# Rule numbers by one-hot products instead of 32 indirect gathers, with the early stages in one block

### What is the reference?

```python
def _L0_tok_ref(token_ids, base_embeddings, rule_transform, token_rules):
    base_embeds = base_embeddings[token_ids]        # 8000 x 64, f32
    rule_indices = token_rules[token_ids]           # 8000 numbers below 100
    rule_matrices = rule_transform[rule_indices]    # 100 x 64 x 64
    return jnp.einsum('bsd,bsde->bse', base_embeds, rule_matrices)
...
h = _L0_tok_ref(x, ...)
h = h + _L0_attn_ref(_layernorm(h), ...)    # attention
h = h + _L0_ffn_ref(_layernorm(h), ...)     # LSTM over 256 steps
h = h + _L1_attn_ref(_layernorm(h), W)      # attention
h = h + _L1_ffn_ref(_layernorm(h), ...)     # 64 experts, two for each token
```

### Which lines change?

The rule table (8000 numbers) is loaded as 125 rows of 64. A token's number is split into a row and a column of that table. TensorE spreads the row numbers over the partitions, VectorE compares them with the partition's number, and TensorE multiplies the one-hot matches with the table; VectorE picks the column by a second one-hot mask, a product and a sum. GpSimd gathers embeddings only. The zeros are written from another buffer, in three stores as soon as it is filled; the load of the matrices waits for them. Some fills move to ScalarE or behind the rule mask. The mask is made in four groups. What was three blocks is one block, with semaphores in place of the block ends: a scatter waits for the routing, the zeros, and its own group of eight gathers. Semaphores of the later norms are shared, which changes none of their work.

```diff
-        constants_and_ids(nc, m, s, ins)
-        gather_and_prepare(nc, m, s, ins)
-        rule_blocks(nc, m, s, ins)
+        tokens(nc, m, s, ins)
...
@ GpSimd (after the constants)
-            for t in range(NT):
-                pool.indirect_dma_start(m.rule_i[:, t:t + 1], None, col(ins["L0_tok_token_rules"]), index).then_inc(rules_got, 16)
+            pool.wait_ge(made, COLUMN)
             for t in range(NT):
-                pool.indirect_dma_start(m.h[:, t, :], None, ins["L0_tok_base_embeddings"], index).then_inc(m.tokens_got, 16)
+                pool.indirect_dma_start(m.h[:, t, :], None, ins["L0_tok_base_embeddings"], index).then_inc(got[t // GROUP], 16)
+            pool.wait_ge(m.zeroed, 3 * 16)
+            pool.wait_ge(routed, 1)
             for t in range(NT):
+                if t % GROUP == 0:
+                    pool.wait_ge(got[t // GROUP], 16 * GROUP)
                 pool.indirect_dma_start(rows_in, index, m.h[:, t, :], None).then_inc(scattered, 16)
@ DMA queue of SyncE
-            sp.wait_ge(rules_got, 16 * NT)
+            sp.wait_ge(m.zeroed, 3 * 16)
             sp.dma_start(m.rules[0:s.C, :, :], ins["L0_tok_rule_transform"].rearrange("r d c -> d r c")).then_inc(m.loaded_rules, 16)
+            sp.wait_ge(scattered, 16 * NT)
+            load_turns(sp, m, turns, x_in, turned)
@ ScalarE
-            act.wait_ge(filled, 1)
-            act.wait_ge(rules_got, 16 * NT)
-            quarters = ...
+            act.dma_start(m.table_i[0:HI, :], ins["L0_tok_token_rules"].rearrange("(h l) -> h l", l=LO)).then_inc(table_in, 16)
+            act.wait_ge(filled, 2)
+            thirds = m.rows_in.ap()[0:s.RULE_ZEROS, :].rearrange("(q p r) c -> q p (r c)", p=P, q=3)
+            for q in range(3):
+                act.dma_start(thirds[q], m.xc[:].rearrange("p t c -> p (t c)")).then_inc(m.zeroed, 16)
+            (ScalarE copies fill the lower half of m.rules, and the ones of m.xseq)
@ TensorE
+            for c in range(chunks):                      # 8 chunks of 4 tiles
+                if c >= SPREAD:
+                    pe.wait_ge(hi_matched, c - SPREAD + 1)
+                for a in range(CHUNK):
+                    t = CHUNK * c + a
+                    ins_ = nc.tensor.matmul(spread_of(c)[:, a * P:(a + 1) * P], m.ident_b[:, t:t + 1].to_broadcast([NT, P]), m.hi_b[:], ...)
+                ins_.then_inc(hi_spread, 1)
...
+            for c in range(chunks):
+                pe.wait_ge(hi_matched, c + 1)
+                for a in range(CHUNK):
+                    t = CHUNK * c + a
+                    ins_ = nc.tensor.matmul(table_rows(t // GROUP)[:, t % GROUP * LO:(t % GROUP + 1) * LO], matches(t), m.table_b[0:HI, :], ...)
+                if c % 2 == 1:
+                    ins_.then_inc(looked_up, 1)
+            for g in range(NT // GROUP):
+                pe.wait_ge(routing.masked, g + 1)
+                count_choices(nc, m, s, routing, range(g * GROUP, (g + 1) * GROUP))
             route_pe(nc, m, s, pe, routing)
             prepare_weights_pe(nc, m, s, pe, prep_done, prep_copied)
@ VectorE
-            nc.vector.memset(m.place[:], 0.0).then_inc(filled, 1)
+            nc.vector.memset(m.xc[:], 0.0).then_inc(filled, 1)
...
+            for c in range(chunks):
+                dve.wait_ge(hi_spread, c + 1)
+                nc.vector.tensor_scalar(matches_of(c), spread_of(c)[0:HI, :], m.row_f[0:HI, 0:1], None, ALU.is_equal).then_inc(hi_matched, 1)
...
+            link(nc.vector.tensor_tensor(m.sq[:], m.lo_col[:].unsqueeze(2).to_broadcast(shape),
+                                         m.iota[:, 0:LO].unsqueeze(1).to_broadcast(shape), ALU.is_equal))
+            for g in range(NT // GROUP):
+                link(nc.vector.tensor_tensor(m.msg[:, t, :], m.sq[:, t, :], table_rows(g)..., ALU.mult))
+                link(nc.vector.tensor_reduce(m.rule_f[:, t], m.msg[:, t, :], AX, ALU.add))
+            for g in range(NT // GROUP):
+                nc.vector.tensor_tensor(mask[:, t, :], m.rule_f[:, t]..., m.iota[:, 0:R]..., ALU.is_equal).then_inc(routing.masked, 1)
+            (17 fills of about 4 us that were ahead of the mask)
             route_dve(nc, m, s, dve, routing)
+            dve.sem_inc(routed, 1)
             prepare_weights_dve(nc, m, s, dve, prep_done, prep_copied)
```

More of the change, by code:

```diff
@@ L31 @@
 WARMERS = 4
+TABLE_ROW = 64
 def col(ap):
@@ L81, in __init__ @@
         self.EXPERTS, _, self.HID = w1.shape
+        assert self.VOCAB % TABLE_ROW == 0 and self.VOCAB // TABLE_ROW <= P and self.RULES <= 256
         assert self.C == 64 and self.L == 2 * P and self.HID == P and self.NT == 32
@@ L150, in __init__ @@
         self.id_col = sb("id_col", [P, NT], I32)
-        self.rule_i = sb("rule_i", [P, NT], I32)
+        self.hi_b = sb("hi_b", [NT, P], BF16)
+        self.lo_col = sb("lo_col", [P, NT])
+        self.row_f = sb("row_f", [P, 1])
+        self.ident_b = sb("ident_b", [NT, NT], BF16)
+        self.table_i = sb("table_i", [P, TABLE_ROW], I32)
+        self.table_b = sb("table_b", [P, TABLE_ROW], BF16)
         self.rule_f = sb("rule_f", [P, NT])
@@ L253, in __init__ @@
         self.step, self.steps = self.sem("vector_step"), 0
+        self.norm_signals = [[self.sem(f"norm{k}_{n}") for n in ("centred", "squared", "summed", "root", "scaled")] for k in range(2)]
         self.zeroed = self.sem("zeroed")
@@ L261, in sem @@
         return self.ctx.enter_context(self.nc.semaphore(name))
[L264 to L306, removed]
 def prepare_weights_pe(nc, m, s, pe, pe_done, cp):
@@ L359, in prepare_weights_dve, with tokens, matches, matches_of @@
     link(nc.vector.tensor_copy(m.wvp[:], bank[6][0:C + 1, 0:C]))
[L362 to L367, removed]
-    routing = Routing(m, s, R, s.RULE_ROWS, s.RULE_BLOCKS, "rule", m.mask[:, 0:NT * R])
+def tokens(nc, m, s, ins):
+    NT, C, R = s.NT, s.C, s.RULES
+    HI, LO = s.VOCAB // TABLE_ROW, TABLE_ROW
+    turns = s.rule_turns
+    ids_in, table_in = m.sem("ids_loaded"), m.sem("rule_table_loaded")
+    built = m.sem("const_built")
+    made, id_turned, hi_spread, hi_matched, looked_up, filled, routed = (
+        m.sem(f"ids_{x}") for x in ("made", "turned", "hi_spread", "hi_matched", "looked_up", "filled", "routed"))
+    CLAMPED, COLUMN, HIGH, SELECTOR, LOW, TABLE = range(1, 7)
+    SQUARES, IDENT, ALL_BUILT = 4, 5, 10
+    got = [m.sem(f"tokens_gathered{g}") for g in range(NT // GROUP)]
+    scattered = m.sem("rule_scattered")
+    x_in = [m.sem(f"rule_x{k}") for k in range(2)]
+    y_out = [m.sem(f"rule_y{k}") for k in range(2)]
+    turned, copied, multiplied, kept = (m.sem(f"rule_{x}") for x in ("turned", "copied", "multiplied", "kept"))
+    prep_done, prep_copied = m.sem("prep_product"), m.sem("prep_copied")
+    rows_in, rows_out = m.rows_in.ap(), m.rows_out.ap()
+    routing = Routing(m, s, R, s.RULE_ROWS, s.RULE_BLOCKS, "rule", m.mask[:, 0:NT * R])
+    CHUNK = 4
+    chunks = NT // CHUNK
+    SPREAD = 3
+    def matches(t):
+        return (m.first, m.second)[t // (NT // 2)][0:HI, t % (NT // 2) * P:(t % (NT // 2) + 1) * P]
+    def matches_of(c):
+        half = (m.first, m.second)[c // (chunks // 2)]
+        return half[0:HI, c % (chunks // 2) * CHUNK * P:(c % (chunks // 2) + 1) * CHUNK * P]
+    def spread_of(c):
+        return m.bank[1 + c % SPREAD]
+    def table_rows(g):
+        return m.bank[4 + g][:, 0:GROUP * LO]
     with nc.Block() as block:
@@ L372, in _ @@
         def _(pool):
+            nc.gpsimd.memset(m.ident[:], 0.0).then_inc(built, 1)
+            nc.gpsimd.memset(m.anti[:], 0.0).then_inc(built, 1)
+            nc.gpsimd.memset(m.upto[:], 1.0).then_inc(built, 1)
+            nc.gpsimd.memset(m.before_b[:], 1.0).then_inc(built, 1)
+            pool.wait_ge(built, SQUARES)
+            for mat, cmp, fill, base, mult, step_ in (
+                    (m.ident, ALU.not_equal, 1.0, 0, 1, -1), (m.anti, ALU.not_equal, 1.0, -(P - 1), 1, 1),
+                    (m.upto, ALU.is_ge, 0.0, 0, -1, 1), (m.before_b, ALU.is_gt, 0.0, 0, -1, 1)):
+                nc.gpsimd.affine_select(out=mat[:], in_=mat[:], compare_op=cmp, fill=fill, base=base,
+                                        pattern=[[step_, P]], channel_multiplier=mult).then_inc(built, 1)
@@ L374, in _ @@
+            nc.gpsimd.iota(m.row_f[:], pattern=[[0, 1]], base=0, channel_multiplier=1,
+                           allow_small_or_imprecise_dtypes=True).then_inc(built, 1)
+            nc.gpsimd.iota(m.iota[:], pattern=[[1, 256]], base=0, channel_multiplier=0,
+                           allow_small_or_imprecise_dtypes=True).then_inc(built, 1)
+            pool.wait_ge(made, COLUMN)
             for t in range(NT):
                 index = bass.IndirectOffsetOnAxis(ap=m.id_col[:, t:t + 1], axis=0)
-                pool.indirect_dma_start(m.rule_i[:, t:t + 1], None, col(ins["L0_tok_token_rules"]), index).then_inc(rules_got, 16)
+                pool.indirect_dma_start(m.h[:, t, :], None, ins["L0_tok_base_embeddings"], index).then_inc(got[t // GROUP], 16)
@@ L377, in _ @@
```

(218 more changed lines are left out.)

1 line of the change is left out of this document (removed).

### What does the profiler show before the change?

The page is one execution under the profiler, slowest core; times in us unless marked ns, Lnnn a source line. Parts: engine busy times, 40 slices in busy tenths (PEclk is TensorE's granted clock), DMA queues, the critical chain, the costliest instruction groups (busy, mean ns, idle before and its releaser), DMA issues. The chain is left out here.

```text
span 1054.2 us, 18206 instructions
## 1 busy us (share of the span) xinstructions
PE 701.3 (67%) x5681; PEld 495.1 (47%) x5686; DVE 546.2 (52%) x1952; ACT 362.6 (34%) x1786; POOL 295.9 (28%) x318
## 2 busy tenths in 40 slices
PE   0051037449934888888888888884896768999900
PEld 0020035328823555555555555552575517899900
DVE  6150112157587555455554555547567864688821
ACT  0000013224534555555555555554453101333300
POOL 6773720274125000000000000000112057735665
PEclk9995569766776999999999999996896555999955
DMA  1195024312100200000000000000500000566612
GB/s 21 44 160 20 26 68 106 73 24 61 31 1 40 101 1 2 1 2 1 2 2 1 2 2 2 1 2 1 82 0 0 1 15 27 142 142 144 141 38 51
DMA packets 105242, 41.59 MB, mean 39 GB/s; under 512 B 94455, under 2 KB 100826, under 8 KB 104922
## 3 DMA queue, kind: packets, MB, share of 16 engines
q1 hardware_dynamic: 59450, 21.11, 8.7%
q0 software_dynamic: 8192, 7.37, 5.2%
q10 hardware_dynamic: 37536, 12.33, 4.7%
HBM read 20.60 MB, written 20.19 MB: 39 GB/s over the span
## 5 line engine op out<-in xcount | busy, mean ns | idle before, releaser
L1126 PE MATMUL bank<-mask,ones_b 128*64 128x512 bf16 x832 | 227.2, 386 | 0.0
L1114 PEld LDWEIGHTS bank<-ring,wh 128*64 128x64 f32 x2048 | 138.4, 137 | 167.1 <-DVE ring L1204 167.1
L1114 PE MATMUL bank<-ring,wh 128*64 128x16 f32 x2048 | 163.3, 212 | 52.9 <-DVE ring L1204 52.9
L819 POOL TENSOR_TENSOR an<-xc,rstd 128x128 f32<-128x128 f32 (+1 forms) x32 | 13.9, 442 | 472.6 <-POOLq L824 400.7
L592 ACT COPY xT<-bank 64x256 f32<-64x256 f32 x148 | 54.4, 368 | 155.2 <-PE bank L583 90.6
L1198 DVE TENSOR_TENSOR terms<-forget,cells 64x16 f32<-64x16 f32 x256 | 43.2, 169 | 101.1 <-ACT forget L1141 101.1
L1141 ACT ACTIVATE forget<-bank 64x16 f32<-64x16 f32 x256 | 45.5, 178 | 136.2 <-PE bank L1114 136.2
L1462 POOL DMA_INDIRECT rows_in<-xc,pos_i x64 | 62.5, 977 | 68.2 <-POOLq L1417 49.0
L1204 DVE TENSOR_TENSOR ring<-emit,tanc 64x16 f32<-64x16 f32 x256 | 43.0, 168 | 72.3 <-ACT tanc L1150 72.3
L1126 PEld LDWEIGHTS bank<-mask,ones_b 128*64 128x64 bf16 x832 | 70.4, 108 | 15.7 <-issue 5.5
L1150 ACT ACTIVATE tanc<-cells 64x16 f32<-64x16 f32 x256 | 55.4, 216 | 43.0 <-DVE cells L1201 43.0
(11 more groups left out here) (230 smaller groups left out, 1349.7 us busy)
## 6 DMA issues: line engine op xcount, KB each, us to landing
xb<-rows_in SPq DMA_DIRECT2D x76, 128.0 KB, 2.2
rows_out<-yb ACTq DMA_DIRECT2D x48, 128.0 KB
rows_in<-place SPq DMA_DIRECT2D x2, 1792.0 KB, 8.6
rows_in<-place ACTq DMA_DIRECT2D x4, 768.0 KB, 11.2
rows_out<-hT ACTq DMA_DIRECT2D x22, 128.0 KB, 2.6
late<-in_L_ffn_W SPq DMA_DIRECT2D x1, 2048.0 KB
late<-in_L_tok_rule_transform SPq DMA_DIRECT2D x1, 1600.0 KB, 26.8
rows_in<-xc,pos_i POOLq DMA_INDIRECT x64, 2.1
```

Source lines behind the costliest of these rows:

```text
L1114: nc.tensor.matmul(gate_sums(q, k), m.wh[:, q * C:(q + 1) * C], m.ring[:, (k - 1) % RING, :], start=False, stop=True, skip_group_check=Tru ...
L1126: nc.tensor.matmul(m.bank[2 * (w % 3)][C:P, :], m.ones_b[:, 0:C], m.mask[:, 0:512], start=True, stop=True, skip_group_check=True)
```

### How long did it take before?

| what | value |
|---|---|
| time, median of 3 runs | 1062.98 us (1062.79 to 1073.92) |
| the profiled execution's own time | 1056.11 us |
| its span, first to last instruction | 1054.2 us |
| busy: TensorE, VectorE, ScalarE, GpSimd | 701.3, 546.2, 362.6, 295.9 us |
| first scatter of embeddings starts | 101.75 us |
| first load of a turn is issued | 143.10 us |
| last ScalarE store of the rule products is issued | 199.69 us |

### What was predicted before the run?

GpSimd's indirect DMAs set the early end; without 32 gathers they end at 48 to 50 us, routing at 49, so scatters start some 52 us sooner than 101.75. 1063 less 52 gives 1011 us, between 1001 and 1021.

### What happened to the run time?

| what | before | after |
|---|---|---|
| time, median | 1063.1 us (1062.79 to 1073.92, 4 runs) | 1019.54 us (1018.27 to 1033.57, 4 runs) |
| the profiled execution's own time | 1056.11 us | 1018.40 us |
| first scatter of embeddings | 101.75 us | 47.90 us |
| first load of a turn | 143.10 us | 89.27 us |
| last ScalarE store of the rule products | 199.69 us | 145.61 us |

What follows compares the result with a forecast made beforehand.

Steps and rivals of the forecast that it cites:

- GpSimd's row of indirect DMAs: Embedding gathers on GpSimd, before the scatters: from about 5 us, 32 times 1.25 us, plus 3 to 5, ending at 48 to 50.
- Late landings: Gathers before the scatters: their median lag of 10.4 us no longer matters, since the first scatters need only the first group.
- The lookup: Rule numbers on VectorE: about 10,000 columns, an estimated 11 us from about 6 us, some 3 us of TensorE waits, ready at 20.
- The places: End of the routing, the rival path to GpSimd's gathers: finished at 49 us, both paths meeting near 50.
- the routing, copied from before at 21.4 us: From mask to places: 24.8 us before, less a 3.4 us wait for zeros; 21.4 more after moved fills at 28.
- The strongest way to end slower: VectorE's lookup holds every GpSimd gather at 4.04 us plus 0.30: end at 144 us, kernel about 1105; slower by over 1%: 0.02.
- The 3 to 5 us allowed for this: Embedding gathers on GpSimd: extra time where VectorE's mask holds them up, as the earlier gather of 4.04 us shows.
- The start of the scatters: First scatter of embeddings on GpSimd: some 52 us earlier than at 101.75 us.
- everything behind moves forward unchanged: All behind the scatters' start, 32 scatters and rule products included, stays the same and moves forward as much: 1063 less 52.
- The range: Whole kernel's time: between 1001 and 1021 us around the predicted 1011 us.

### Why was the prediction right, and which step of it failed?

The main cause of the measured 43.6 us is that 32 indirect gathers left GpSimd's queue, and a block end with them. With the gathers put back and the rest of the change kept, the first scatter came at 87.08 us instead of 47.90, and the kernel took 1061.2 us instead of 1019.5. The gathers hold 39.2 us. The block end, with the zeros and matrices that are now written earlier, holds the other 14.7 us (87.08 to the 101.75 of the kernel before).

- The forecast had GpSimd's row of indirect DMAs set the start of the scatters. This was right: the first scatter is issued 0.30 us after the last gather ends at 47.60 us, 0.4 us short of the forecast 48 to 50. Each issue takes 0.94 us and 0.30 us more, and lands 10.5 us later in the median. The Trainium skill says, in "Perfetto Trace Analysis", section "DMA Instruction — SWDGE (GPSIMD)", that the profiled end of such a DMA is the last descriptor written and not the last byte moved; the two numbers agree with it.
- Late landings were to matter no more. Right: they land as late as before (10.4 and 10.5 us in the median), and GpSimd no longer waits for the last one: 0.30 us of idleness before the first scatter instead of 12.71.
- The lookup was put at about 11 us of VectorE and 3 us of waits, 14 in all. It took 13.6 us, from 6.18 to 19.76, but VectorE was busy for 13.3 of them: a multiply or sum over 512 columns took 0.69 us, 1.35 ns a column where the forecast had 1.1, and the waits came to 0.3 us. Two errors of 2 to 3 us cancelled, so the right total is luck.
- The places were forecast for 49 us, level with GpSimd. They came at 45.11. The step that was mis-sized is the routing, copied from before at 21.4 us: from the first count to the places it took 17.95 us (27.16 to 45.11), since the counts of the four mask groups run under the mask and the fills behind it (15 of them, 23.45 to 27.13). Before, the mask ended at 51.26 us and the first count was read at 54.36, 3.1 us later.
- The strongest way to end slower, that VectorE holds every gather at 4.04 us, did not happen: in two traces of the changed kernel the longest took 1.90 and 3.10 us, one gather beside one long compare, and all 32 took 2.5 and 3.7 us more than the 40.1 us that 32 gathers of rule numbers took before. The 3 to 5 us allowed for this were about right.
- The start of the scatters was forecast 52 us earlier. It came 53.9 us earlier in the first traces of the two kernels and 52.5 in the second ones.
- The step that failed is that everything behind moves forward unchanged. The rule products do: their last store moves by 54.1 us. But the second attention took 74.9 us after and 63.2 us before in the first two traces, 11.7 us given back, and the first attention 2.6 us more. There the granted clock was 0.71 to 0.74 of full speed in windows where the kernel before had 1.00; a product of queries and keys took 554 ns instead of 382. TensorE's instructions there are the same. The change does not bring these falls every time, nor is the kernel before free of them: a second trace of the changed kernel has 1.00 and 63.2 us there, and 1010.28 us in all, while a second trace of the kernel before has 0.70 to 0.74, 76.9 us, and 1077.19.

Without the second attention the two kernels took 1013.6 and 960.1 us, 53.6 apart, against 43.6 with it. So in the medians too some 10 us are given back there. That is why 1011 us became 1019.5. The range had 10 us to either side and no term for this; that 1019.5 still fell inside it, near its top, is luck.

The changed code leans to the lower clock there. Taking the first scatter's start and the 784 us of all other stages off an execution's time leaves an estimate of the two attentions together. Of 40 executions of the kernel before, 22 have the short attentions (172 to 178 us) and 18 the long ones (183 us or more). Of 22 executions with the new early stages, 1 has the short ones: 1 of 8 of the changed kernel, none of 10 with the gathers put back, none of 4 with 43 unread gathers ahead. That is far from an even draw, if the executions are independent. The earlier start is an unlikely cause, since the kernel with the unread gathers starts its scatters at 102.8 us, as late as the kernel before, and took 1074.0 us. Nor does the lean need the lookup, since the kernel with the gathers put back has none. What the three share and the kernel before lacks are the one block, the early zeros, the moved fills and the shared semaphores; which of them brings the lean, and how, stays open.

### What carries over to other kernels?

An indirect gather on GpSimd cost 1.25 us of its queue here whether it fetched 128 numbers of 4 bytes or 128 rows of 256, so gathers of small numbers can cost as much as gathers of rows; a table of 8000 small numbers can be looked up by TensorE and VectorE while GpSimd does the rest, here in 13.6 us beside 42 us of gathers. Where a block ends behind gathers, look at their landing and not at their issue: with waits by groups instead of a block end, GpSimd was idle for 0.30 us instead of 12.71, though the gathers landed as late. And compare two versions stage by stage, in more than one trace each: a stage that the change does not touch moved by 11.7 us between two single traces.

### What did the runs show of the hardware that was not expected?

TensorE's granted clock falls to half inside a stage in which TensorE hardly rests. The stage begins with one rest, here of 5.83 us, until GpSimd has made the first normalised tile; after it TensorE waits for 0.40 us at most before the first fall. TensorE's timeline in the changed kernel's first trace:

```profile
690.39 3.59 PE L875 MATMUL bank<-mask,ones_b 128*128 128x512 bf16 x8 [5.83 <-POOL an L860]
...
694.82 2.32 PE L884 MATMUL bank<-aT,mqk 64*64 64x256 f32 x8 [0.40 <-ACT aT L991]
```

Finer windows of the same trace, in the second attention (columns as in the windows of the experiments):

```profile
704.00:708.00 4.00, 3.67 (x33) 3.44 (x32) 1.58 (x5) 0.87 (x4) 1.59 (x4) 1.00 0.00 0
708.00:712.00 4.00, 4.00 (x14) 2.17 (x15) 1.74 (x5) 1.49 (x6) 0.00 (x0) 0.86 0.00 0
712.00:716.00 4.00, 4.00 (x11) 3.12 (x10) 2.31 (x5) 2.04 (x8) 0.00 (x0) 0.50 0.00 0
716.00:720.00 4.00, 4.00 (x18) 3.35 (x17) 2.92 (x10) 3.03 (x9) 0.00 (x0) 0.50 0.00 0
720.00:724.00 4.00, 4.00 (x33) 4.00 (x32) 2.06 (x6) 0.30 (x1) 1.07 (x3) 0.86 0.00 0
724.00:728.00 4.00, 3.67 (x18) 1.86 (x18) 1.93 (x5) 2.08 (x8) 0.52 (x2) 1.00 0.00 0
```

Full speed here is 2.4 GHz and half is 1.2 GHz; the fall at about 711 us (by the mean of 0.86 from 708 to 712 us) comes after 3.67 of 4 us busy and then no idle time at all, and the same work kept the full clock to its end in the second trace of the same kernel. The Trainium skill, in "TensorE: Matmul & The Clock Gate", section "HAM oscillation — how this bites in real kernels", ties such falls to stretches in which TensorE idles while it waits for data. The rest of 5.83 us is a stretch of waiting, but the clock is full after it, 1.00 from 704 to 708 us; between it and the fall there is no other. The same page says in "What's actually happening" that the monitor's window does not start with the kernel, so that the point at which the clock changes differs from run to run. The two traces of each kernel, 63.2 against 74.9 and 76.9 us for one stage, go with that, but no run here shows that it is the cause.
